# Moving the items of an attention stage to other tiles, and turning v in two halves

## The chip, the core and the metric

One core of a Trainium2 chip runs the whole program. TensorE (PE) multiplies, ScalarE (ACT), VectorE (DVE) and GpSimd (POOL) do the rest, SyncE (SP) issues the DMAs. The metric is the device time of the core in microseconds. Three runs of the kernel before took 1928.24, 1930.61 and 1930.35 us; the median is 1930.35 us.

## What is computed

Two transformer layers over 1024 tokens of width 512: attention, feed-forward, attention, feed-forward, each between layer norms. The change lies in the second attention alone (layer 1): 32 query heads of width 128, and 8 heads of k and v, each shared by 4 query heads.

```python
q = (hidden_states @ w_q).reshape(B, S, Hkv, g, D)
k = (hidden_states @ w_k).reshape(B, S, Hkv, D)
v = (hidden_states @ w_v).reshape(B, S, Hkv, D)
scores = jnp.einsum('bqhgd,bkhd->bhgqk', q, k) * scale
scores = jnp.where(causal, scores, -jnp.inf)
probs = jax.nn.softmax(scores.astype(jnp.float32), axis=-1).astype(q.dtype)
attn = jnp.einsum('bhgqk,bkhd->bqhgd', probs, v)
return attn.reshape(B, S, Hq * D) @ w_o
```

## The kernel before, in words

`attention` (L887) runs a loop over the 8 k/v heads, called groups here. A group has 4 query heads, and each query head is two units: an even unit takes the query blocks 0, 1, 6, 7 (of 128 tokens each), an odd unit the blocks 2, 3, 4, 5. A unit is walked in tiles `kb` of 128 keys, 8 in an even unit and 6 in an odd one. For each tile TensorE transposes the probabilities of up to four blocks into one of two banks (L1519), ScalarE copies the bank as the high part `pt_h` (L1281), VectorE subtracts to get the low part `pt_l` (L1378), and two tiles later (`LAG`) TensorE multiplies v with both parts (`times_v`, L1487). The high and low parts make up for the reduced precision of the fast matmul: every product is three matmuls, high by high, high by low and low by high (`three`, L383). The transposes of a tile wait until `pt_l` of the tile two before is done, since that frees their bank.

Between the tiles stand the items, which prepare what later units need. `steps` (L917) says which item stands at which tile of which unit; all engines walk the same list, in order, so it is the order written out by hand that sets the work of each engine. Within one tile TensorE issues the items first, then the transposes, then the value product. The body of the loop is units 2 to 9: units 8 and 9 are units 0 and 1 of the next group, and the scores are made two units ahead. The items:

- `S` (v, b): scores of block b of unit v, 1024, 896, 256 and 128 keys wide in an even unit, 768, 640, 512 and 384 in an odd one. VectorE adds the mask and takes the minimum (L1323), which frees the slot, and ScalarE takes the exponential (L1243). VectorE inverts the sums at tile 0 of the next unit (L1360) and GpSimd scales the probabilities (L1169).
- `Q`, `K`: projections of q and k, 24 matmuls of 512 columns each. ScalarE takes the high part (L1238), VectorE the low part (L1316); the latter frees the slot.
- `VT`: v projected transposed, in two items of 512 tokens and 12 matmuls each; VectorE copies each to `vt` (L1335). `V`: 8 transposes of `vt` (L1444), then the high and the low part over 1024 columns. The first value product of unit 8 waits for the low part.
- `W`: a quarter of the output projection of two heads, 12 matmuls; VectorE adds it to `acc` (L1353), which frees the slot.

Every item's result goes into one of two slots of PSUM in turn (`slot_of`, L1039). So an item waits until VectorE has read the item two before it (`vacant`). VectorE works its list in order, items of kind S and V ahead of the tile's `pt_l`, all others behind it; ScalarE puts an exponential one tile late, and ahead of the tile's high part where the tile has a projection (`LONG`, L915). At tile 1 of each unit VectorE also takes the low part of the last unit's output (`low_out`, L1366), behind `pt_l`.

The places before are these two lines and the ones that the diff removes:

```python
S_AT = ((1, 3, 5, 6), (0, 1, 3, 4)) if one else ((0, 2, 4, 6), (0, 1, 3, 4))
for b, t in zip((3, 2, 1, 0), S_AT[u % 2]): out[t].append(("S", v, b))
```

`one` is true: the branches for layer 0 inside this function aren't used, layer 0 has a function of its own.

Of the kernel before, what the change touches and what calls it, by code (L numbers as in the profile page):

```python
# [13 lines left out]
F32 = mybir.dt.float32  # L14
# [3 lines left out]
ALU = mybir.AluOpType  # L18
# [3 lines left out]
P = 128  # L22
# [864 lines left out]
def attention(core, name, layer, consts, acc, xh, xl, io):  # L887
# [22 lines left out]

    S_AT = ((1, 3, 5, 6), (0, 1, 3, 4)) if one else ((0, 2, 4, 6), (0, 1, 3, 4))

# [4 lines left out]
    def steps(u, has_next):  # L917

        v = u + AHEAD
        out = [[] for _ in range(KBS[u % 2])]  # L920
        if v < UNITS or has_next:
            for b, t in zip((3, 2, 1, 0), S_AT[u % 2]):
                out[t].append(("S", v, b))
        j = (u + 3) // 2
        if one and u % 2 and (j < GH or has_next):
            out[2].append(("Q", j))
        if one and u == UNITS - 3 and has_next:
            out[5].append(("K", GH))
        if one and u == UNITS - 2 and has_next:
            out[2].append(("VT", 0))  # L930
            out[4].append(("VT", 1))
        if one and u == UNITS:
            out[2].append(("V", GH))
        if one and u in (UNITS // 2, UNITS):
            for c, t in enumerate((3, 4, 6, 7)):
                out[t].append(("W", (4 if u == UNITS else 0) + c))
        if not one and u in (UNITS - 1, UNITS):
            out[2].append(("R", u - (UNITS - 1)))
        if not one and u == UNITS + 1:
            for c, t in enumerate((1, 2, 4, 5)):  # L940
                out[t].append(("W", 4 + c))
        return out
# [11 lines left out]

    start = [("K", 0), ("VT", 0), ("VT", 1), ("Q", 0), ("V", GH), ("Q", 1)] if one else []
    start += [("S", u, b) for u in range(AHEAD) for b in (3, 2, 1, 0)]
# [10 lines left out]
    with core.stage(name) as sb:  # L967
# [57 lines left out]
        OUTS = UNITS if one else 2  # L1025
        HIS = 2 + GH

# [42 lines left out]
        with nc.Block() as block:  # L1070
# [54 lines left out]
            def _(pool):  # L1125
# [12 lines left out]
                def prepare(g, what, j, count, place):  # L1138

                    if what == "kv":  # L1140
                        pool.wait_ge(kv_loaded, g * 32 + (32 * j + 32))
                        if j:
                            pool.wait_ge(slot_full, full_before(g, ("VT", 1), ("VT", 1)))
                        split(wkv_raw[:, :, :], wkvh[:, :, :], wkvl[:, :, :], count, kv_split)
                    elif what == "q":
                        pool.wait_ge(q_loaded[j % 2], g * 32 + (j // 2) * 16 + 16)
                        if place is place_start and j == 2:
                            pool.wait_ge(slot_full, full(0, place_start[("Q", 0)]))
                        elif j > 2:
                            pool.wait_ge(slot_full, q_used(g, j))  # L1150
                        split(wq_raw[:, j % 2, :, :], wqh[:, j % 2, :, :], wql[:, j % 2, :, :], count, q_split)
                    else:
                        pool.wait_ge(wo_loaded[j % 2], g * 32 + (j // 2) * 16 + 16)

                        pool.wait_ge(slot_full, full(g, place_turn[("W", 3)]) if j >= 2 else g * N + (N + N0))
                        split(wo_raw[:, j % 2, :], wo_h[:, j % 2, :], wo_l[:, j % 2, :], count, wo_split)
# [78 lines left out]
            def _(act):  # L1235
# [10 lines left out]
                def item(g, place, it):  # L1246
# [5 lines left out]
                    elif it[0] == "V":  # L1252
                        high(g, n, 1, vh[:, :, :].rearrange("p b n -> p (b n)"), 1.0)
                    elif it[0] == "Q":
                        high(g, n, 2, qh[:, it[1] % 2, :], -DH1 ** -0.5)
                    elif it[0] == "R":
                        s = it[1]
                        act.wait_ge(out_scaled, g * OUTS + (s + 1 + 2))
                        act.activation(out_view(at_h, 0, s), bank_view(scaled, s), ACT.Copy).then_inc(out_hi, 1)
# [8 lines left out]
                def unit(g, place, has_next, u):  # L1268
                    late = []
                    for kb, its in enumerate(steps(u, has_next)):  # L1270
                        for it in its:
                            if it[0] == "V":
                                item(g, place, it)
                        if any(it[0] in LONG for it in its):
# [7 lines left out]
                        if one and kb == LAG - 1 and u:  # L1282
                            high_out(g, place, u - 1)
                        for it in [it for it in its if it[0] in "KQ"] + late:
                            item(g, place, it)
# [19 lines left out]
            def _(dve):  # L1305
# [20 lines left out]
                def item(g, place, it, his):  # L1326
# [6 lines left out]
                    elif it[0] == "VT":  # L1333
                        dve.wait_ge(slot_full, full(g, n))
                        dve.tensor_copy(vt[:, it[1] * HALF:(it[1] + 1) * HALF], slot_of(n)[:, 0:HALF]).then_inc(slot_free, 1)  # L1335
                    elif it[0] == "V":
                        low_part(g, n, his + 1, vh[:, :, :].rearrange("p b n -> p (b n)"),
                                 vl[:, :, :].rearrange("p b n -> p (b n)"), 1.0)
                    elif it[0] == "Q":
# [29 lines left out]
                def unit(g, place, has_next, u, his):  # L1369

                    for kb, its in enumerate(steps(u, has_next)):
                        for it in its:
                            if it[0] in "SV":
                                item(g, place, it, g * HIS + his)
                                his += it[0] == "V"
                        n, c = first_tile[u] + kb, tile_col(u, kb)
# [8 lines left out]
                        for it in its:  # L1385
                            if it[0] not in "SV":
                                item(g, place, it, g * HIS + his)
                                his += it[0] in ("K", "Q")
                    return his
# [21 lines left out]
            def _(pe):  # L1411
# [11 lines left out]
                def item(g, place, it):  # L1423
# [6 lines left out]
                    elif it[0] == "VT":  # L1430
                        cols = slice(it[1] * HALF, (it[1] + 1) * HALF)
                        mm = products(pe, out[:, 0:HALF], [pr for k in range(KT) for pr in three(
                            wkvh[:, k, P:2 * P], wkvl[:, k, P:2 * P], xh[:, k, cols], xl[:, k, cols])])
                    elif it[0] == "R":
# [6 lines left out]
                    elif it[0] == "V":  # L1441
                        pe.wait_ge(slot_free, read(g, place[("VT", 1)]))
                        for b in range(TB):
                            mm = pe.transpose(out[:, b * P:(b + 1) * P], vt[:, b * P:(b + 1) * P], ident[:, :])  # L1444
                    elif it[0] == "Q":
# [41 lines left out]
                def times_v(g, place, u, kb):  # L1487
                    n, j, s, c = first_tile[u] + kb, u // 2 % GH, u % 2, tile_col(u, kb)
                    pe.wait_ge(pt_lo, g * TURN + (n + 1 + 2))
                    if kb == 0 and one and u == UNITS:  # L1490
                        pe.wait_ge(slot_free, read(g, place_turn[("V", GH)]))
                    if kb == 0 and one and place is place_start:
                        pe.wait_ge(slot_free, read(g, place_start[("V", GH)]))
                    if kb == 0 and one:
# [845 lines left out]
```

## Time and profile before

| | |
|---|---|
| median of three runs | 1930.35 us |
| the profiled execution: time, span | 1928.96 us, 1927.2 us |
| mean granted TensorE clock over the span | 0.951 of full speed |
| TensorE (PE) busy | 1703.8 us, 88% of the span |
| VectorE, ScalarE, GpSimd busy | 55%, 41%, 33% |
| DMA | 13.2% of the 16 engines' span |

The layer-1 attention takes the stretch from about 720 us to 1810 us of the span. The page's idle time in front of a group of instructions is what the engine lost waiting for the releaser named behind the arrow. A matmul's end is modelled: in a stream the next one starts some time before it, so the spacing of the starts is what a matmul costs, and the idle time in a row counts from the modelled end.

### The profile page before, as it was taken

What the parts mean: (1) busy time and instruction counts of PE and PEld (TensorE: products, weight loads), DVE (VectorE), ACT (ScalarE), POOL (GpSimd) and SP (SyncE); (2) the same over time, 40 slices, a digit from 0 to 9 for tenths busy, and PEclk for the clock granted to TensorE, in tenths of its full rate; (3) what the DMA queues carried; (4) which work ended last, traced back from release to release, by engine and by line L of the source; (5) the groups of instructions that cost most, each with busy time, mean ns of one, the idle gap of its engine ahead of it and who ended that gap; (6) DMA issues with size and microseconds to landing.
All of it is one profiled execution on the core that took longest, in us unless ns stands there. A gap on an engine that the chain in (4) does not pass through costs nothing. (4 is left out here: it accounts for less than half of the span.)

```text
span 1927.2 us, 28065 instructions
## 1 busy us (share of the span) xinstructions
PE 1703.8 (88%) x8922; PEld 1326.4 (69%) x8922; DVE 1060.8 (55%) x2304; ACT 794.7 (41%) x1756; POOL 639.7 (33%) x622
## 2 busy tenths in 40 slices
PE   4979999857999928999999999999999999999675
PEld 3845555544777716877887877878778778878553
DVE  4477777374555463645545645555555455555644
ACT  3137777632222232533533444444445335334331
POOL 3023222333332232532532543433334425323401
PEclk9979999987999959999999999999999999999878
DMA  3621211122112021000000010000000000000212
GB/s 111 147 46 40 37 19 19 31 71 59 45 33 72 0 65 39 23 6 28 22 5 28 22 33 0 27 27 5 22 27 22 5 27 22 16 0 12 81 41 87
DMA packets 69897, 68.63 MB, mean 36 GB/s; under 512 B 10549, under 2 KB 47047, under 8 KB 69818
## 3 DMA queue, kind: packets, MB, share of 16 engines
q1 hardware_dynamic: 69832, 67.82, 13.2%
q8 instruction: 34, 0.56, 0.1%
q14 instruction: 31, 0.25, 0.0%
HBM read 53.75 MB, written 13.63 MB: 35 GB/s over the span
## 5 line engine op out<-in xcount | busy, mean ns | idle before, releaser
L1169 POOL TENSOR_TENSOR a_probs<-a_probs,a_rinv 128x128 f32<-128x128 f32 (+7 forms) x256 | 285.7, 1148 | 629.2 <-DVE a_rinv L1360 629.2
L1378 DVE TENSOR_TENSOR a_pt_l<-bank,a_pt_h 128x256 fp32r<-128x256 f32 (+1 forms) x448 | 222.5, 499 | 405.5 <-ACT a_pt_h L1281 401.4
L1281 ACT ACTIVATE a_pt_h<-bank 128x256 fp32r<-128x256 f32 (+1 forms) x448 | 199.3, 445 | 566.6 <-PE bank L1519 566.1
L1323 DVE CUSTOM_DVE_ANT_0 a_probs<-slot,mask 128x1024 f32<-128x1024 f32 (+7 forms) x256 | 192.9, 754 | 66.6 <-PE slot L379 59.8
L828 DVE CUSTOM_DVE_ANT_0 a_junk<-slot,mask 128x128 f32<-128x128 f32 (+7 forms) x256 | 181.2, 752 | 58.3 <-PE slot L850 56.7
L1519 PE MATMUL bank<-ident,a_probs 128*128 128x128 f32 x1152 | 202.3, 276 | 6.6 <-POOL a_probs L1169 5.4
L1243 ACT ACTIVATE a_probs<-a_probs,a_low 128x1024 f32<-128x1024 f32 (+7 forms) x256 | 197.5, 774 | 23.7 <-DVE a_low L1323 22.8
L379 PE MATMUL bank<-a_pt_h,a_vh 128*128 128x256 f32 (+1 forms) x448 | 178.1, 398 | 15.6 <-DVE a_vl L1316 15.6
L812 ACT ACTIVATE a_pt<-bank 128x512 f32<-128x512 f32 (+3 forms) x384 | 161.1, 498 | 56.1 <-PE bank L877 53.7
L379 PE MATMUL slot<-a_kh,a_qh 128*128 128x512 f32 (+3 forms) x384 | 138.1, 360 | 37.4 <-DVE a_ql L1316 14.1
L1519 PEld LDWEIGHTS bank<-ident,a_probs 128*128 128x128 f32 x1152 | 143.6, 141 | 36.6 <-POOL a_probs L1169 6.2
L379 PE MATMUL bank<-a_pt_h,a_vl 128*128 128x256 f32 (+1 forms) x448 | 143.6, 321 | 0.0
L379 PE MATMUL bank<-a_pt_l,a_vh 128*128 128x256 f32 (+1 forms) x448 | 143.3, 320 | 0.0
L379 PE MATMUL slot<-a_kh,a_ql 128*128 128x512 f32 (+3 forms) x384 | 135.3, 352 | 0.0
L379 PE MATMUL slot<-a_kl,a_qh 128*128 128x512 f32 (+3 forms) x384 | 134.1, 349 | 0.0
L379 PEld LDWEIGHTS slot<-a_kh,a_qh 128*128 128x128 f32 x384 | 73.1, 190 | 65.8 <-DVE a_ql L1316 27.5
L379 PE MATMUL slot<-a_wo_h,a_at_h 128*128 128x512 f32 x256 | 102.8, 401 | 1.5 <-DVE a_at_l L1366 1.5
L379 PE MATMUL slot<-xh,a_wqh 128*128 128x512 f32 x256 | 102.3, 400 | 1.5 <-DVE a_ql L1316 1.5
L379 PE MATMUL slot<-a_wo_l,a_at_h 128*128 128x512 f32 x256 | 101.2, 395 | 0.0
L379 PE MATMUL slot<-a_wo_h,a_at_l 128*128 128x512 f32 x256 | 101.0, 395 | 0.0
L379 PEld LDWEIGHTS bank<-a_pt_h,a_vh 128*128 128x128 f32 x448 | 85.5, 191 | 21.4 <-issue 17.3
L379 PE MATMUL slot<-xl,a_wqh 128*128 128x512 f32 x256 | 100.2, 391 | 0.0
(286 smaller groups left out, 3618.1 us busy)
## 6 DMA issues: line engine op xcount, KB each, us to landing
wq_raw<-in_L_attn_w_q SPq DMA_DIRECT2D x32, 256.0 KB, 6.1
a_wo_raw<-in_L_attn_w_o SPq DMA_DIRECT2D x32, 256.0 KB
f_raw<-in_L_ffn_qweight_gu SPq DMA_DIRECT2D x80, 64.0 KB, 2.3
s_x_in<-x_after SPq DMA_DIRECT2D x4, 1024.0 KB, 5.6
a_q_stack<-q_parts SPq DMA_DIRECT2D x30, 128.0 KB
f_raw<-in_L_ffn_qweight_down SPq DMA_DIRECT2D x10, 256.0 KB, 3.3
q_first<-q_parts SPq DMA_DIRECT2D x18, 128.0 KB, 4.7
acc<-in_L_attn_resid SPq DMA_DIRECT2D x2, 1024.0 KB, 5.4
```

The lines of the kernel that those rows point to most:

```text
L379: mm = pe.matmul(out, w, m, start=start and n == 0, stop=stop and n == len(pairs) - 1)
L812: act.activation(pt[n % PT][:, j, 0:w], ring_bank(it)[:, 0:w], ACT.Exp, scale=-1.0).then_inc(ring_free, 1)
L828: dve.tensor_tensor_reduce(junk[:, s_home[n][0] * HALF:s_home[n][0] * HALF + w], score_bank(n, 0, w), mask[:, T - w:T], 1.0, 3e38, ALU.add ...
L1169: pool.tensor_tensor(block_of(u, b), block_of(u, b), rinv[:, u % NB, b:b + 1].to_broadcast([P, width(u, b)]), ALU.mult).then_inc(norm_done, 1)
L1243: act.activation(block_of(u, b), block_of(u, b), ACT.Exp, bias=low[:, i, b:b + 1], scale=-1.0, accum_out=sums[:, i, b:b + 1]).then_inc(exp ...
L1281: act.activation(pt_h[:, n % 4, c:HALF], tbank[n % 2][:, c:HALF], ACT.Copy).then_inc(pt_hi, 1)
L1323: dve.tensor_tensor_reduce(block_of(u, b), slot_of(n)[:, 0:w], mask[:, T - w:T], 1.0, 3e38, ALU.add, ALU.min, low[:, i, b:b + 1]).then_inc ...
L1378: dve.tensor_tensor(pt_l[:, n % 4, c:HALF], tbank[n % 2][:, c:HALF], pt_h[:, n % 4, c:HALF].bitcast(F32), ALU.subtract).then_inc(pt_lo, 1)
L1519: t = pe.transpose(tbank[n % 2][:, b * P:(b + 1) * P], block_of(u, b)[:, kb * P:(kb + 1) * P], ident[:, :])
```

## The change

Scores of units 4 and 8 move to tiles 0 to 3, those of unit 5 to tiles 0 and 1 (two each), and the last score of the other odd units from tile 4 to tile 5. The output projection moves to tiles 4 to 7. In unit 5, k moves from tile 5 to tile 2 and q from tile 2 to tile 3. v is projected in one item of 24 matmuls and 1024 columns at tile 4 of unit 6 (before: two at tiles 2 and 4). Its 8 transposes become two items of 4, at tiles 0 and 3 of unit 8 (before: one at tile 2), each with a high and a low part of 512 columns; the value products of unit 8 wait for the first half at tile 0 and for the second at tile 4. VectorE takes the low parts of v behind the tile's `pt_l`, ScalarE its high parts behind the tile's `pt_h`. At the start the same items come as K, VT, Q, V, V, Q.

```diff
-    S_AT = ((1, 3, 5, 6), (0, 1, 3, 4)) if one else ((0, 2, 4, 6), (0, 1, 3, 4))
+    def scores_at(u):
+        if not one:
+            return ((0, 2, 4, 6), (0, 1, 3, 4))[u % 2]
+        if u in (UNITS // 2, UNITS):
+            return 0, 1, 2, 3
+        if u == UNITS - 3:
+            return 0, 0, 1, 1
+        return ((1, 3, 5, 6), (0, 1, 3, 5))[u % 2]
...
         if one and u % 2 and (j < GH or has_next):
-            out[2].append(("Q", j))
+            out[3 if u == UNITS - 3 else 2].append(("Q", j))
         if one and u == UNITS - 3 and has_next:
-            out[5].append(("K", GH))
+            out[2].append(("K", GH))
         if one and u == UNITS - 2 and has_next:
-            out[2].append(("VT", 0))
-            out[4].append(("VT", 1))
+            out[4].append(("VT", 0))
         if one and u == UNITS:
-            out[2].append(("V", GH))
+            out[0].append(("V", 0))
+            out[3].append(("V", 1))
         if one and u in (UNITS // 2, UNITS):
-            for c, t in enumerate((3, 4, 6, 7)):
+            for c, t in enumerate((4, 5, 6, 7)):
                 out[t].append(("W", (4 if u == UNITS else 0) + c))
...
-    start = [("K", 0), ("VT", 0), ("VT", 1), ("Q", 0), ("V", GH), ("Q", 1)] if one else []
+    start = [("K", 0), ("VT", 0), ("Q", 0), ("V", 0), ("V", 1), ("Q", 1)] if one else []
...
                     elif it[0] == "V":
-                        high(g, n, 1, vh[:, :, :].rearrange("p b n -> p (b n)"), 1.0)
+                        act.wait_ge(slot_full, full(g, n))
+                        part = slice(4 * it[1], 4 * it[1] + 4)
+                        act.activation(vh[:, part, :].rearrange("p b n -> p (b n)"), slot_of(n)[:, 0:HALF], ACT.Copy).then_inc(hi_done, 1)
...
-                        dve.tensor_copy(vt[:, it[1] * HALF:(it[1] + 1) * HALF], slot_of(n)[:, 0:HALF]).then_inc(slot_free, 1)
+                        dve.tensor_copy(vt[:, :], slot_of(n)[:, :]).then_inc(slot_free, 1)
...
-                            if it[0] in "SV":
+                            if it[0] == "S":
                                 item(g, place, it, g * HIS + his)
...
                     elif it[0] == "VT":
-                        cols = slice(it[1] * HALF, (it[1] + 1) * HALF)
-                        mm = products(pe, out[:, 0:HALF], [pr for k in range(KT) for pr in three(
-                            wkvh[:, k, P:2 * P], wkvl[:, k, P:2 * P], xh[:, k, cols], xl[:, k, cols])])
+                        mm = project(out, lambda k: wkvh[:, k, P:2 * P], lambda k: wkvl[:, k, P:2 * P])
...
-                        pe.wait_ge(slot_free, read(g, place[("VT", 1)]))
-                        for b in range(TB):
-                            mm = pe.transpose(out[:, b * P:(b + 1) * P], vt[:, b * P:(b + 1) * P], ident[:, :])
+                        pe.wait_ge(slot_free, read(g, place[("VT", 0)]))
+                        for b in range(4):
+                            a = 4 * it[1] + b
+                            mm = pe.transpose(out[:, b * P:(b + 1) * P], vt[:, a * P:(a + 1) * P], ident[:, :])
...
-                    if kb == 0 and one and u == UNITS:
-                        pe.wait_ge(slot_free, read(g, place_turn[("V", GH)]))
+                    if kb in (0, 4) and one and u == UNITS:
+                        pe.wait_ge(slot_free, read(g, place_turn[("V", kb // 4)]))
```

The counts of the waits on `hi_done` follow (seven high parts a group instead of six), and so do the waits at the start and of the k/v weights.

## Rows read from the trace of the kernel before

**Rows 1.** Busy time by engine in one group, then TensorE clock, DMA share, GB/s.
```profile
1037.00:1174.00 137.00, 129.20 (x708) 109.22 (x708) 73.39 (x156) 57.99 (x136) 53.86 (x50) 0.99 0.07 19
```

**Rows 2.** Waits of TensorE in seven groups: us in total, times, longest.
```profile
PE bank L379 <- DVE a_vl L1316: 15.6, 7, 2.2
PE slot L379 <- DVE a_ql L1316: 12.3, 28, 0.4
PE slot L379 <- DVE acc L1353: 11.0, 14, 0.9
PE slot L379 <- DVE a_kl L1316: 8.6, 7, 1.2
PE slot L379 <- DVE a_vt L1335: 1.8, 7, 0.3
```

**Rows 3.** TensorE in order of time around v: start us, us, instruction, [idle, releaser].
```profile
891.14 0.50 PE L379 MATMUL bank<-a_pt_h,a_vh 128*128 128x512 f32 x1 [2.23 <-DVE a_vl L1316]
1027.07 0.50 PE L379 MATMUL bank<-a_pt_h,a_vh 128*128 128x512 f32 x1 [2.23 <-DVE a_vl L1316]
1157.80 1.06 PE L1444 MATMUL slot<-ident,a_vt 128*128 128x128 f32 x8
1161.31 0.50 PE L379 MATMUL bank<-a_pt_h,a_vh 128*128 128x512 f32 x1 [2.23 <-DVE a_vl L1316]
1702.87 0.50 PE L379 MATMUL bank<-a_pt_h,a_vh 128*128 128x512 f32 x1 [2.23 <-DVE a_vl L1316]
```

**Rows 4.** TensorE in stretches: us, busy, granted clock, DMA share, GB/s.
```profile
1162.00:1165.00 3.00, 3.00 (x10) 0.50 0.00 0
1127.00:1130.00 3.00, 3.00 (x18) 1.00 0.00 0
```

**Rows 5.** All engines in order of time in unit 3, behind q.
```profile
1077.54 0.60 PE L1519 MATMUL bank<-ident,a_probs 128*128 128x128 f32 x4
1079.72 1.22 DVE L1316 SCALAR_TENSOR_TENSOR a_ql<-slot,a_qh 128x1024 fp32r<-128x1024 f32 x1 [0.23 <-ACT a_qh L1238]
1080.17 0.40 PE L379 MATMUL bank<-a_pt_h,a_vl 128*128 128x512 f32 x1
1081.00 0.45 PE L379 MATMUL slot<-a_kh,a_qh 128*128 128x384 f32 x1 [0.43 <-DVE a_ql L1316]
1081.47 0.55 DVE L1378 TENSOR_TENSOR a_pt_l<-bank,a_pt_h 128x384 fp32r<-128x384 f32 x1
1082.55 0.27 PE L1519 MATMUL bank<-ident,a_probs 128*128 128x128 f32 x1
```

**Rows 6.** In order of time, behind the v projection and the last output projection.
```profile
1136.85 0.38 PE L1519 MATMUL bank<-ident,a_probs 128*128 128x128 f32 x2
1138.03 0.68 DVE L1335 COPY a_vt<-slot 128x512 f32<-128x512 f32 x1
1180.09 0.27 PE L1519 MATMUL bank<-ident,a_probs 128*128 128x128 f32 x1
1180.92 1.21 DVE L1353 TENSOR_TENSOR acc<-acc,slot 128x1024 f32<-128x1024 f32 x1
```

**Rows 7.** VectorE by shape, seven groups: count, busy us, mean ns, idle before.
```profile
L1378 DVE TENSOR_TENSOR a_pt_l<-bank,a_pt_h 128x512 fp32r<-128x512 f32 x112 | 77.3, 690 | 160.4 <-ACT a_pt_h L1281 157.4
L1366 DVE TENSOR_TENSOR a_at_l<-bank,a_at_h 128x512 fp32r<-128x512 f32 x56 | 38.1, 680 | 0.0
L1323 DVE CUSTOM_DVE_ANT_0 a_probs<-slot,mask 128x1024 f32<-128x1024 f32 x28 | 34.3, 1224 | 18.7 <-PE slot L379 18.7
L1323 DVE CUSTOM_DVE_ANT_0 a_probs<-slot,mask 128x896 f32<-128x896 f32 x29 | 31.7, 1091 | 26.8 <-PE slot L379 25.2
L1378 DVE TENSOR_TENSOR a_pt_l<-bank,a_pt_h 128x384 fp32r<-128x384 f32 x56 | 30.9, 553 | 0.0
L1323 DVE CUSTOM_DVE_ANT_0 a_probs<-slot,mask 128x256 f32<-128x256 f32 x29 | 12.1, 416 | 0.0
```

More of the change, by code:

```diff
@@ L921, in steps @@
         if v < UNITS or has_next:
-            for b, t in zip((3, 2, 1, 0), S_AT[u % 2]):
+            for b, t in zip((3, 2, 1, 0), scores_at(u)):
                 out[t].append(("S", v, b))
@@ L1025, in attention @@
         OUTS = UNITS if one else 2
-        HIS = 2 + GH
+        HIS = 3 + GH
         W_FIRST = [("kv", 0), ("q", 0), ("q", 1), ("q", 2)]
@@ L1142, in prepare @@
                         if j:
-                            pool.wait_ge(slot_full, full_before(g, ("VT", 1), ("VT", 1)))
+                            pool.wait_ge(slot_full, full_before(g, ("VT", 0), ("VT", 0)))
                         split(wkv_raw[:, :, :], wkvh[:, :, :], wkvl[:, :, :], count, kv_split)
@@ L1270, in unit @@
                     for kb, its in enumerate(steps(u, has_next)):
-                        for it in its:
-                            if it[0] == "V":
-                                item(g, place, it)
                         if any(it[0] in LONG for it in its):
@@ L1283, in unit @@
                             high_out(g, place, u - 1)
-                        for it in [it for it in its if it[0] in "KQ"] + late:
+                        for it in [it for it in its if it[0] in "KQV"] + late:
                             item(g, place, it)
@@ L1334, in item @@
                         dve.wait_ge(slot_full, full(g, n))
-                        dve.tensor_copy(vt[:, it[1] * HALF:(it[1] + 1) * HALF], slot_of(n)[:, 0:HALF]).then_inc(slot_free, 1)
+                        dve.tensor_copy(vt[:, :], slot_of(n)[:, :]).then_inc(slot_free, 1)
                     elif it[0] == "V":
-                        low_part(g, n, his + 1, vh[:, :, :].rearrange("p b n -> p (b n)"),
-                                 vl[:, :, :].rearrange("p b n -> p (b n)"), 1.0)
+                        part = slice(4 * it[1], 4 * it[1] + 4)
+                        dve.wait_ge(hi_done, his + 1)
+                        dve.tensor_tensor(vl[:, part, :].rearrange("p b n -> p (b n)"), slot_of(n)[:, 0:HALF],
+                                          vh[:, part, :].rearrange("p b n -> p (b n)").bitcast(F32), ALU.subtract).then_inc(slot_free, 1)
                     elif it[0] == "Q":
@@ L1372, in unit @@
                         for it in its:
-                            if it[0] in "SV":
+                            if it[0] == "S":
                                 item(g, place, it, g * HIS + his)
-                                his += it[0] == "V"
                         n, c = first_tile[u] + kb, tile_col(u, kb)
@@ L1385, in unit @@
                         for it in its:
-                            if it[0] not in "SV":
+                            if it[0] != "S":
                                 item(g, place, it, g * HIS + his)
-                                his += it[0] in ("K", "Q")
+                                his += it[0] in ("K", "Q", "V")
                     return his
@@ L1489, in times_v @@
                     pe.wait_ge(pt_lo, g * TURN + (n + 1 + 2))
-                    if kb == 0 and one and u == UNITS:
-                        pe.wait_ge(slot_free, read(g, place_turn[("V", GH)]))
-                    if kb == 0 and one and place is place_start:
-                        pe.wait_ge(slot_free, read(g, place_start[("V", GH)]))
+                    if kb in (0, 4) and one and u == UNITS:
+                        pe.wait_ge(slot_free, read(g, place_turn[("V", kb // 4)]))
+                    if kb in (0, 4) and one and place is place_start:
+                        pe.wait_ge(slot_free, read(g, place_start[("V", kb // 4)]))
                     if kb == 0 and one:
```

## The prediction

> **What bounds the kernel now.** First the page's busy shares, then the busy time by stretch: TensorE is busy for 129.2 of 137 us in a piece a little longer than one group [rows 1], so this stage is bound by TensorE, and the rest of the question is what holds it in the remaining 7.8 us. The waits say it: low part of v, low part of q, `acc`, low part of k and copy of `vt`, 15.6 + 12.3 + 11.0 + 8.6 + 1.8 = 49.3 us over seven groups [rows 2]. All are waits of an item, or of the value product, for VectorE to have read a slot. GpSimd, half idle, and the DMA, at a 0.07 share, are far behind [rows 1].
>
> Then the timeline, for what a wait really costs. Matmuls of 512 columns start 0.23 us apart, so the work behind the one at 1080.17 could have started at 1080.40; it started at 1081.00, 0.60 us later, with 0.43 shown as idle [rows 5]. The shown idle leaves out 0.17 us. The first matmul behind a wait takes 0.1 longer (0.50 us [rows 3] against 0.40 [rows 5]). So a wait costs its idle time and 0.27 us. For one group, from the means of [rows 2]: q 4 x (0.44 + 0.27) = 2.8; `acc` 2 x (0.79 + 0.27) = 2.1; k 1.5; v 2.5; `vt` 0.5. Together 9.4 us.
>
> The wait for v costs more than that. From 1162 to 1165, just behind it, the granted clock is 0.50, the 1.2 GHz level; behind the wait for k, 1.23 us long, it is 1.00 [rows 4]. From 1027.07 to 1161.31, a group without such a fall, 134.24 us pass; the six groups from 891.14 to 1702.87 take 811.73, which is 6.3 us more than six times 134.24 [rows 3]. I count this as four falls at 1.6 us.
>
> **The change part by part.** TensorE's work stays the same to the matmul: v's 24 matmuls in one item instead of 12 and 12, 8 transposes in two fours. What changes is where it waits. I follow each moved item against VectorE's list: the matmuls by their spacing (0.23 us for 512 columns, in proportion below), VectorE by its durations, less the 0.08 by which neighbours overlap, and 0.06 from VectorE's end to TensorE (1080.94 to 1081.00 [rows 5]).
>
> *Units 3, 7, 9* (last score to tile 5). The score no longer stands at 1081.00. The transposes and the value product of tile 4 (0.92 us) go ahead of it, so TensorE reaches it at 1081.32, and q's low part ended at 1080.94: no wait. Late next are the transposes of tile 5: they need `pt_l` of tile 3, at 1082.02 [rows 5], and TensorE is there at 1081.85. Cost 0.3 each, for 0.7 before. Bounds: 0 (VectorE a little earlier) and 0.7 (the wait only changes its name).
>
> *Units 4 and 8, output projection to tiles 4 to 7.* The two waits for `acc` go: between two projections stand now only transposes and a value product, and a projection lasts 2.7 us against `pt_l` and `acc`, 1.6. The scores at tiles 0 to 3 instead wait for minima of 1.22 and 1.09 us [rows 7], while TensorE has about 2 us a tile. In unit 4 I get 0.15 for the first projection, which needs the slot of the 256-column score, whose minimum stands behind `low_out`. Bounds 0 and 0.5 (one 256-column minimum, [rows 7]).
>
> *Unit 5.* Its second score stands right behind the first, and needs the slot of unit 4's last projection. The `acc` add of that slot ends 2.04 us behind the start of tile 7's transposes (1180.09 to 1182.13 [rows 6]); TensorE needs 1.5 us (value product, first score). Cost 0.7; bounds 0.4 and 1.1 (as the `acc` waits before). k at tile 2 has its low part 5.5 us (all of q) before anyone asks: the 1.5 us go. It is also asked for some 10 us earlier; its weights on GpSimd come from unit 4, whose four output projections lie between, and cost nothing; their DMA is older still. Late next is what stands behind q at tile 3: q's low part ends 3.4 us behind q's last matmul (1077.54 to 1080.94 [rows 5]), 3.2 here with the smaller `pt_h` ahead of it, then comes `pt_l` of tile 4, to 3.6. The first transposes of unit 6 want its bank at 2.6. Cost 1.05; bounds 0.6 and 2.2 (0.7 and 1.5, what q and k cost this unit before). The score behind these waited for k or q; it no longer does.
>
> *v in one item.* The copy to `vt` becomes 1024 columns: 1.21 us by `acc`'s row, for 0.68 before, and the score at tile 6 waits for it: copy started 1.18 us behind tile 4's transposes [rows 6], so the slot is free at 2.45, against 1.5 for TensorE. Cost 1.0 for 0.5 before; bounds 0.5 and 1.5.
>
> *v in two halves.* The first value product of unit 8 has its half by then: the 2.5 us and the falls of the clock go. What is late next is the ring: the first half's low part (0.69 as the 512-column `pt_l`, [rows 7]) is queued on VectorE behind the 1024-column minimum, `pt_l` and the inversion, and the 256-column score wants its slot: 0.3. Behind that low part VectorE has the 896-column minimum, `pt_l` (384), `low_out` and the 256-column minimum, which frees the slot for the second half. From the end of the first score these eight sum to some 5.7 us (1.22, 0.69, 0.17, 0.69, 1.09, 0.55, 0.68, 0.42, less overlaps, plus 0.35 and the two reads of accumulators); TensorE is there at 4.8. Cost 1.0, together 1.3; bounds 0.3 and 2.5 (the whole wait as before). Splitting the passes costs ScalarE and VectorE some 0.2 us each, hidden: tile 4's value product wants the second half only two projections later.
>
> Sum for one group: 0.9 + 0.15 + 0.7 + 1.05 + 1.0 + 1.3 = 5.1, for 9.4. Seven groups: 30 us. The falls of the clock: 6.3. Start: q's second head waits behind the second half of v, +0.6 (one 512-column low part). First and last groups, which have no v: q once each and `acc`, less unit 5: -0.9. Together 36.6 us. The profiled execution took 1928.96 (span 1927.2): 1892.4. It lies 1.4 below the median shown, so on its scale **1893.8 us**.
>
> **The clock and a rule.** The row shows the clock at 0.50 behind eight transposes and 2.23 us idle, and at 1.00 behind 1.23 us idle without them [rows 3, 4]. I put the fall down to the long idle time, and no wait in the sum is over 1.1 us.
>
> The Trainium skill ("TensorE: Matmul & The Clock Gate", Part 4, PE-mode transpose) says that transposes don't count as busy for the clock the way matmuls do. By it the transposes have their part in the falls, and they stay, now twice in unit 8, the second time with a wait ahead; no row separates them from the idle time.
>
> **Rivals.**
> 1. *The clock still falls at v.* Four transposes, a wait of 0.9 ahead of them, and two more behind. For: v is where it falls now [rows 4]. Against: in the groups from 1027.07 it didn't fall with the same wait [rows 3], so it is a near thing, and the idle time more than halves. Four falls return 6.3: 1900.
> 2. *The new waits at their upper ends.* VectorE's list is longer behind each moved item than I follow it, and every wait only changes its name: 3 x 0.7 + 0.5 + 1.1 + 2.2 + 1.5 + 2.5 = 9.9 a group, nothing gained but the falls, 6.3 less 7 x 0.5: 1927.5, so the change doesn't do what it moves for. For: the same two slots and the same VectorE passes stay, and in each unit a wait is left. Against: the margins by which q, k and `acc` are cleared come from rows. Half-way, 7.7 us a group, would be 1912.
> 3. *The new waits at their lower ends*, 0 + 0 + 0.4 + 0.6 + 0.5 + 0.3 = 1.8: 7 x 3.3 less again, 1871. For: ScalarE and VectorE catch up in the long projections. Against: four of my terms are sums of durations with 0.5 to 1 us to spare.
> 4. *Slower: the clock falls at the new waits.* Units 5, 6 and 8 hold five waits in stretches of transposes and short matmuls. One mechanism, 1.6 us each fall: it takes back the 30 us from three falls a group (7 x 3 x 1.6 = 34); with all five it is 56 against 30, some 1956. For: the fall comes in just such a place now. Against: the wait for k, in the same sort of place, kept the full clock [rows 4].
>
> **How the numbers follow.** The forecast as worked out, 1885 to 1905 with the single terms off by a third: 0.62. Rival 1: 0.12, inside. Rival 3 and what lies towards it: 0.10. Rival 2: half-way 0.07, at its end 0.05. Rival 4: 0.04. A measurement of this kernel tells 0.2%, 3.9 us, from no change. Faster: 0.62 + 0.12 + 0.10 + 0.07 = 0.91; the same 0.05; slower 0.04. The range takes in the half-way case of rival 2 and half of the way to rival 3: 1881 to 1912.
>
> **What the new profile would show.** Waits of TensorE for `a_vl` in front of a value product gone; for `a_kl` gone; for `a_ql` gone in the loop. In their place: `a_pt_l` in front of transposes (tile 5 behind q, 0.2 us; unit 6 behind unit 5, about 1 us), `acc` once a group at 0.4 or so idle, `a_vt` at 0.8, and `a_low` in front of v's second transposes at 0.8. From one group to the next some 130.0 us for 134.24, with no 0.50 in the granted clock behind v. The forecast is wrong if the group takes over 132 us or under 128, or if the time of the stage before or behind moves.

## The result, and the profile after

| | us | ratio to the kernel before, 95% interval |
|---|---|---|
| before, four runs | 1930.48 (1928.24 to 1931.09) | |
| after, four runs | 1895.82 (1891.14 to 1898.52) | 0.9818 [0.9801, 0.9836] |
| predicted | 1893.8 (1881 to 1912) | |

The kernel after is 1.8% faster, 2.0 us off the forecast. Its profiled execution took 1898.52 us, the longest of the four. From the page of the kernel after, the span and the first lines of the busy times (us, share of the span, instructions):

```profile
span 1896.8 us, 28103 instructions
PE 1698.3 (90%) x8922; PEld 1323.8 (70%) x8922; DVE 1057.6 (56%) x2304; ACT 797.5 (42%) x1764; POOL 643.2 (34%) x622
```

TensorE makes the same 8922 matmuls and transposes. Its busy time over the span is 5.5 us less than before. From the first transposes of the stage to its last value product it is 6.9 us less (979.2 for 986.1), which fits the falls of the clock that are gone there (6.3 in the forecast). The other 25 us of the 30.4 that the span lost are idle time. The same stretch length as in [rows 1], a little over a group, TensorE alone (us, busy, granted clock, DMA share, GB/s), and two short stretches behind v's first and second transposes (1150.00 and 1155.88), for [rows 4]:

```profile
1037.00:1174.00 137.00, 133.97 (x750) 1.00 0.07 19
1151.00:1154.00 3.00, 2.75 (x20) 1.00 0.00 0
1158.00:1161.00 3.00, 3.00 (x17) 1.00 0.00 0
```

133.97 of 137 us are busy, for 129.20, at the full clock throughout. The waits of TensorE from 770 to 1770, which takes in the seven groups and the last one, for [rows 2] (us in total, times, longest):

```profile
PE bank L1526 <- DVE a_pt_l L1386: 8.3, 11, 1.4
PE slot L379 <- DVE a_vt L1342: 5.5, 7, 0.8
...
PE slot L1451 <- DVE a_low L1330: 3.8, 7, 0.5
PE slot L379 <- DVE acc L1362: 3.3, 8, 0.4
PE slot L379 <- DVE a_low L1330: 1.7, 7, 0.2
```

The waits for `a_vl`, `a_ql` and `a_kl` are gone from the loop; `acc` has shrunk from 11.0 to 2.9 us in the seven groups (the eighth wait is the last group's); `a_pt_l` (6.0 in the seven groups), `a_low` and a longer `a_vt` have come. One of each, TensorE in order of time, for [rows 3] and [rows 5]:

```profile
946.75 0.34 PE L379 MATMUL slot<-a_kl,a_qh 128*128 128x384 f32 x1
946.92 0.33 PE L379 MATMUL slot<-a_kh,a_ql 128*128 128x384 f32 x1
947.34 0.33 PE L1526 MATMUL bank<-ident,a_probs 128*128 128x128 f32 x1
947.42 0.42 PE L379 MATMUL bank<-a_pt_h,a_vh 128*128 128x384 f32 x1
969.43 0.51 PE L379 MATMUL slot<-a_kh,a_qh 128*128 128x512 f32 x1 [0.41 <-DVE acc L1362]
989.13 0.66 PE L1526 MATMUL bank<-ident,a_probs 128*128 128x128 f32 x4 [0.84 <-DVE a_pt_l L1386]
1002.85 0.33 PE L379 MATMUL slot<-a_kh,a_qh 128*128 128x128 f32 x1 [0.78 <-DVE a_vt L1342]
1020.04 0.60 PE L1451 MATMUL slot<-ident,a_vt 128*128 128x128 f32 x4
1025.91 0.66 PE L1451 MATMUL slot<-ident,a_vt 128*128 128x128 f32 x4 [0.54 <-DVE a_low L1330]
1151.64 0.50 PE L379 MATMUL slot<-a_kh,a_qh 128*128 128x512 f32 x1 [0.25 <-DVE a_low L1330]
1669.60 0.60 PE L1451 MATMUL slot<-ident,a_vt 128*128 128x128 f32 x4
```

From 1020.04 to 1669.60 five groups pass, 129.91 us each. In [rows 3] a group takes 135.29 on average and 134.24 without a fall of the clock.

Where the 30.4 us of the two profiles lie: from the first transposes of the stage to its last value product -34.7; the start of the stage +3.6; the stages ahead of it, whose code is unchanged, +2.7; what comes behind -2.0. The prediction calls a move of the stages ahead or behind a sign of being wrong. They differ about as much between the profiles of this case: over all twelve, the first k matmul stands at 721.2 to 724.7 us, and what follows the last value product takes 123.2 to 125.7. So nothing shows that the change moved them. The experiments below tell what of the rest belongs to it.

### The profile page after: what moved, and what is told of

Read it like the earlier page. It is cut to its first block and busy times, and to the rows that moved or that the text cites. A ratio compares the mean times of both kernels' runs of the same rounds, so it can differ in the third digit from the quotient of the medians.

```text
span 1896.8 us, 28103 instructions
## 1 busy us (share of the span) xinstructions
PE 1698.3 (90%) x8922; PEld 1323.8 (70%) x8922; DVE 1057.6 (56%) x2304; ACT 797.5 (42%) x1764; POOL 643.2 (34%) x622
## 5 line engine op out<-in xcount | busy, mean ns | idle before, releaser
L379 PE MATMUL slot<-a_kh,a_qh 128*128 128x512 f32 (+3 forms) x384 | 133.7, 348 | 12.7 <-DVE a_vt L1342 5.5
L379 PE MATMUL slot<-xh,a_wql 128*128 128x512 f32 x256 | 100.7, 393 | 0.0
```

The source lines that it names most:

```text
L379: mm = pe.matmul(out, w, m, start=start and n == 0, stop=stop and n == len(pairs) - 1)
```

## The experiments

Each ratio is against runs of the kernel before on the same chip.

**v alone, and all but v.** `v_alone` is the kernel after with scores, k, q and output projections at their old places; `all_but_v` is the kernel before with these at the new places.

```diff
# v_alone: kernel after, and
...
-        if u in (UNITS // 2, UNITS):
-            return 0, 1, 2, 3
-        if u == UNITS - 3:
-            return 0, 0, 1, 1
-        return ((1, 3, 5, 6), (0, 1, 3, 5))[u % 2]
+        return ((1, 3, 5, 6), (0, 1, 3, 4))[u % 2]
...
-            out[3 if u == UNITS - 3 else 2].append(("Q", j))
+            out[2].append(("Q", j))
...
-            out[2].append(("K", GH))
+            out[5].append(("K", GH))
...
-            for c, t in enumerate((4, 5, 6, 7)):
+            for c, t in enumerate((3, 4, 6, 7)):
```

> The kernel before with v's part of the change alone: v projected in one item at tile 4 of unit 6, turned in two halves at tiles 0 and 3 of unit 8; scores, k, q and output projection at their old places. Theory (each wait is worth its idle time and 0.27 us where it stands, and the fall of the clock belongs to the long wait for v): the 2.5 us wait for v goes in seven groups (-17.5) with the four falls (-6.3); the copy of vt is later by 0.5 (+3.7). But the output projection that now stands behind v's second half at tile 3 needs the slot of the 896-column score just ahead, whose minimum takes 1.1 us: a new wait of about 1.0 idle, +9. Start +1 to +2. Together about -10: 1920 us. Rival (v's part is worth what the whole wait for v was, wherever the scores stand): -17.5 - 6.3 + 3.7 + 1 = -19: 1911 us, and no new wait of an output projection.

> The change without v's part: scores, k, q and output projection at the new places, v in the two old projections at tiles 2 and 4 and one turn at tile 2. Theory: the waits for q go (4 x 0.7 x 7 = -20, and -1.4 in the first and last groups), acc twice a group becomes once (-15 + 5), the wait for k becomes one of 1.1 for pt_l (-10.5 + 7.3); the wait for v stays at 2.5 with its falls of the clock, and v's turn itself waits some 0.4 idle for the slot of the 896-column score (+5); last group +3 (transposes in unit 5 without projections to cover VectorE). Together about -27: 1903 us, with falls of the granted clock behind v. Rival (the places of the scores pay only together with v's halves, since both crowd VectorE in unit 8): v's wait grows by what unit 8 saves elsewhere, 2 to 3 us a group more: about 1920 us.

`v_alone`: 1927.23 us, 0.9993 [0.9982, 1.0005]: no difference, and both expectations missed. `all_but_v`: 1911.51, 0.9900 [0.9885, 0.9915], half-way between its two: its profile has six falls of the clock where the theory left four (3.2 us), and in units 3, 7 and 9 short waits for `pt_l` that the theory left out (0.27 each, 21 times, 5.7; see `odd_score_later`). By the medians the parts give 3 and 19 us, together 13 less than the whole. `v_alone`, TensorE in unit 8:

```profile
1025.39 0.60 PE L1444 MATMUL slot<-ident,a_vt 128*128 128x128 f32 x4
1026.97 0.49 PE L379 MATMUL slot<-a_wo_h,a_at_h 128*128 128x512 f32 x1 [0.98 <-DVE a_low L1323]
1031.89 0.50 PE L379 MATMUL slot<-a_wo_h,a_at_h 128*128 128x512 f32 x1 [1.16 <-DVE a_vl L1339]
```

With the output projections at tiles 3 and 4, right behind v's second half, the first waits for a score's minimum and the second for the slot in which v's second half lies. I had foreseen the first (1.0), not the second. By the prediction's rule the two cost 2.7 us a group, and the longer wait for `vt` 0.5 more: 3.2, for the wait for v (2.5) and the falls of the clock (6.3 over seven, 0.9 a group), of which the trace shows none in the loop. The group is 134.9 us for 135.29. So v in halves gives nothing here while the output projections stand right behind it. That moving them away is what makes the halves pay is read from these two waits; no run has v and the output projections moved without the scores. In `all_but_v` v's wait stands as it was, and the clock falls behind it (TensorE in order of time, and then its granted clock in a stretch):

```profile
1025.36 0.50 PE L379 MATMUL bank<-a_pt_h,a_vh 128*128 128x512 f32 x1 [2.23 <-DVE a_vl L1324]
```

```profile
1027.20:1028.60 1.40, 1.40 (x5) 0.50 0.00 0
```

It falls there in six of seven groups. From v to v, groups with a fall take 132.75 to 132.86 us, the one without 131.21: about 1.6 us each.

**Unit 5 alone.** `unit5_as_before` is the kernel after with unit 5 as it was.

```diff
-            return 0, 0, 1, 1
+            return 0, 1, 3, 4
...
-            out[3 if u == UNITS - 3 else 2].append(("Q", j))
+            out[2].append(("Q", j))
...
-            out[2].append(("K", GH))
+            out[5].append(("K", GH))
```

> The changed kernel with unit 5 as it was: scores at tiles 0, 1, 3, 4, q at tile 2, k at tile 5. Theory: unit 5 has then the waits for q (0.7) and k (1.5) again instead of those for acc (0.7) and pt_l (1.1): +0.4 a group, +3; the last group loses its waits for pt_l in unit 5 and a fall of the clock behind them (1.45 + 0.41 idle, some 1 us of half clock): -3. Together no change against the changed kernel: 1893 to 1898 us. Rival (moving k early is what cleared the wait for k, and it is worth that wait): +10, 1906 us.

1892.23 us, 0.9812 [0.9798, 0.9825]: level with the kernel after, as the theory has it. The group is 130.23 to 130.30 us, 0.36 longer; the last group gives it back. There unit 5 has no k and q, and the scores in two tiles leave `pt_l` late; the kernel after shows in that group, with the granted clock of the stretch behind it:

```profile
1756.76 0.44 PE L1526 MATMUL bank<-ident,a_probs 128*128 128x128 f32 x2 [1.45 <-DVE a_pt_l L1386]
1758.29 0.48 PE L1526 MATMUL bank<-ident,a_probs 128*128 128x128 f32 x1 [0.41 <-DVE a_pt_l L1386]
```

```profile
1758.00:1761.00 3.00, 2.71 (x11) 0.53 0.00 0
```

In the forecast unit 5 gains 2.2 (q and k) and pays 1.75 (`acc` and `pt_l`), 0.45 a group; 0.36 was measured. The trace of `unit5_as_before` has k's 1.22 and q's 0.44 of idle time back, and neither `acc` nor unit 6's `pt_l`.

**The last score of the odd units alone.** `odd_score_later` is the kernel before with one number changed.

```diff
-    S_AT = ((1, 3, 5, 6), (0, 1, 3, 4)) if one else ((0, 2, 4, 6), (0, 1, 3, 4))
+    S_AT = ((1, 3, 5, 6), (0, 1, 3, 5)) if one else ((0, 2, 4, 6), (0, 1, 3, 4))
```

> The kernel before with one place changed: the last score of the odd units at tile 5 instead of 4. Theory: all four waits for q in a group go and nothing takes their place: 4 x 0.7 x 7 = -20, and two more at the ends: 1909 us. Rival from the prediction (the transposes of tile 5 then wait for pt_l, 0.3 each): -11, 1919 us. Rival (the wait passes on whole to what stands behind): 1930 us.

1912.59 us, 0.9908 [0.9893, 0.9923], in time nearest to the theory. A group without a fall is 132.3 us for 134.24: 1.94 for four waits, where by the prediction's rule they cost 2.8. The rest is no row in the list of waits, but can be seen in the spacing above: the 384-column matmul at 946.92 should be followed 0.18 us later, as the one before it was; the transposes start 0.42 later (mostly 0.40 in `odd_score_later`). It is `pt_l` that they wait for: VectorE ended it at 947.28, 0.06 us before they start. Four such waits of 0.22 are 0.88, near the 0.86 that is missing. So something does take the place of the waits for q, as the first rival has it. The modelled end of the matmul in front (946.92 and 0.33) covers most of such a wait.

**What makes the clock fall.** `k_wait_longer` is the kernel before with a second pass of ScalarE ahead of k's high part, so that the wait for k grows; no transposes of v are near. `v_turned_fourfold` is the kernel after with each transpose of v made four times.

```diff
# k_wait_longer (the spare tile and its semaphore left out)
                     elif it[0] == "K":
+                        act.wait_ge(slot_full, full(g, n))
+                        act.activation(spare[:, :], slot_of(n)[:, :], ACT.Copy).then_inc(spared, 1)
                         high(g, n, 0, kh[:, :], 1.0)
# v_turned_fourfold
...
-                            mm = pe.transpose(...)
+                            for _ in range(4):
+                                mm = pe.transpose(...)
```

> The kernel before, with ScalarE copying k once more, to a spare tile, before it takes the high part: the wait for k in front of the next group's first score grows by one pass of 1024 columns, from 1.22 to some 2.2 us idle. No transposes of v stand there. Theory (the clock falls behind an idle time of this length): +0.95 x 7 = +6.6, and in about half of the groups or more the granted clock shows 0.50 behind the wait for k, 1.55 us each, +6 to +11: 1943 to 1948 us. Rival (the transposes of v ahead of the wait make the clock fall): no 0.50 behind the wait for k, +6.6 alone: 1937 us.

> The changed kernel with each transpose of v made four times: 16 transposes in a row in each half, with no wait added. Theory (idle time makes the clock fall, transposes alone do not): the matmuls behind v keep 1.00; 24 more transposes a group at 0.11 us, 2.7 x 7 = +19, and +3 at the start: 1917 us. Rival (transposes count for the clock as little as idle time): 0.5 us idle and 1.8 us of transposes in the second half are as long as the old wait for v, so the clock falls behind it in about half of the groups: +5 to +10 more, 1922 to 1928 us.

`k_wait_longer`: 1941.79 us, 1.0062 [1.0045, 1.0079], just under the theory's range. In three of seven groups (k at 995.53, 1132.29 and 1269.00) the clock falls behind k, where it stayed at 1.00 before ([rows 4] has one of the seven waits, the others are alike); behind the other four waits of the same 2.14 us it stays. Behind v it falls in four, as before. Three falls of 1.6 and seven waits longer by 0.92 are 11.2 us; 12.1 were measured. One of the waits, and two stretches behind k:

```profile
995.53 0.50 PE L379 MATMUL slot<-a_kh,a_qh 128*128 128x512 f32 x1 [2.14 <-DVE a_kl L1320]
```

```profile
996.60:999.00 2.40, 2.40 (x10) 0.50 0.00 0
1132.90:1135.00 2.10, 2.10 (x8) 0.50 0.00 0
```

`v_turned_fourfold`: 1910.50 us, 0.9900 [0.9884, 0.9917]. Sixteen transposes in a row, the second time behind a wait, and the full clock behind them:

```profile
1020.89 1.91 PE L1452 MATMUL slot<-ident,a_vt 128*128 128x128 f32 x16
1027.72 1.97 PE L1452 MATMUL slot<-ident,a_vt 128*128 128x128 f32 x16 [0.59 <-DVE a_low L1330]
```

```profile
1030.00:1033.00 3.00, 3.00 (x15) 1.00 0.00 0
1034.00:1037.00 3.00, 3.00 (x17) 1.00 0.00 0
```

None of the seven groups has a fall, and from v to v they take 132.1 to 132.2 us, 2.3 more than in the kernel after: 24 transposes at 0.11 us, less the wait of 0.25 us in front of the next score, which they cover. The theory's 1917 was 6 too high, for it left that wait in and put 3 us more at the start, which took no longer (44.55 for 45.04). So in these runs a fall comes behind idle time without any transposes of v, and doesn't come behind their transposes with little idle time. Whether transposes next to a long wait add something is not shown.

**A better placement.** `v_under_q` puts unit 5's scores at tiles 0, 1, 1, 2 (in the last group where they were before the change), its k and q and v's second half one tile later each, and v's projection at the last tile of unit 5, five tiles earlier; `v_under_q_scores_first` also orders the start so that the scores come ahead of v; `v_parts_ahead` also has ScalarE and VectorE make v's parts ahead of the tile's `pt_h` and `pt_l`; `after_v_parts_ahead` is the kernel after with that order alone.

```diff
# v_under_q: kernel after, and
-            return 0, 0, 1, 1
+            return (0, 1, 1, 2) if has_next else (0, 1, 3, 4)
...
-            out[3 if u == UNITS - 3 else 2].append(("Q", j))
+            out[4 if u == UNITS - 3 else 2].append(("Q", j))
...
-            out[2].append(("K", GH))
-        if one and u == UNITS - 2 and has_next:
-            out[4].append(("VT", 0))
+            out[3].append(("K", GH))
+            out[5].append(("VT", 0))
...
-            out[3].append(("V", 1))
+            out[4].append(("V", 1))
# v_under_q_scores_first: besides (the first inversion, which moves too, left out)
-    start = [("K", 0), ("VT", 0), ("Q", 0), ("V", 0), ("V", 1), ("Q", 1)] if one else []
+    start = [("K", 0), ("Q", 0), ("VT", 0)] if one else []
     start += [("S", u, b) for u in range(AHEAD) for b in (3, 2, 1, 0)]
+    start += [("V", 0), ("Q", 1), ("V", 1)] if one else []
# v_parts_ahead: besides, on VectorE (on ScalarE likewise, ahead of pt_h; the counts left out)
-                            if it[0] == "S":
+                            if it[0] in "SV":
```

> The changed kernel with the waits that are left covered: scores of unit 5 at tiles 0, 1, 1, 2, k at 3, q at 4 and v's projection at tile 5 of unit 5, so that 5.5 us of matmuls stand behind q; v's second half at tile 4 of unit 8, ahead of the output projection; in the last group unit 5's scores at 0, 1, 3, 4. Theory (each wait left is worth its idle time and 0.27): acc 0.68, pt_l 1.1, vt 1.05 and v's second half 0.8 go, 3.6 us a group, 25 in all, and 3 in the last group: 1867 us; a group takes 126.3 us. Rival (VectorE's list passes them on again, as it passed on the waits for q and k in unit 5): half of it, 1880 us.

> The kernel before this one, and at the start the scores of units 0 and 1 directly behind k, the first q and v's projection; v's halves and the second q behind the scores, and the first sums inverted as soon as unit 0 is through. Theory: the first transposes wait 5.4 us for GpSimd's scaling while TensorE idles, and the second q and v can be made in that time; 45.0 us from the first projection to the first transposes become some 34 to 36 (four projections, the scores, v, and what the clock takes at the start), less one new wait of 1.7 for the second q: -7 to -9 against the kernel before: 1859 us. Rival (GpSimd's scaling comes as late as before, since it waits for the exponentials that follow q's low part): -2, 1865 us.

> The kernel v_under_q_scores_first with one order changed: in unit 8, ScalarE makes the high part of a half of v ahead of that tile's pt_h, and VectorE the low part ahead of that tile's pt_l, as the kernel before did; in v_under_q_scores_first they stand behind them, and so behind the output projection's first two blocks. Theory: the next output projection waits for the slot that v's second half holds, and only because the low part is made late. Then its wait for a_vl (9.3 us over 7 groups, 1.34 each) goes with its 0.27 us around it: 7 x 1.6 = 11.3 us less than v_under_q_scores_first, about 1862 us, group 127.0 us. The wait of 0.25 us in front of the scores for a_low stays. Rival: pt_l of the tile, now behind two more operations of some 0.5 us each, comes late for TensorE, and its value product waits for about as much as the output projection did: the time stays at 1872 to 1875 us, group 128.6 us, with a wait for a_pt_l in unit 8.

> The kernel after with that same order of v's parts (ahead of the tile's pt_h and pt_l) and all places as in the kernel after. There no output projection waits for a_vl: v's second half stands a tile ahead of the first output projection. Theory: the order costs or gives only where a wait shows it, so 1893 to 1897 us, group within 0.3 us of 129.9. Rival: the parts ahead delay pt_l in tiles 0 and 3 of unit 8, and TensorE waits there: 0.5 to 1 us a group, 1899 to 1903 us.

| | us | ratio | group, us |
|---|---|---|---|
| `v_under_q` | 1883.22 | 0.9757 [0.9741, 0.9773] | 128.65 |
| `v_under_q_scores_first` | 1873.48 | 0.9708 [0.9692, 0.9724] | 128.63 |
| `v_parts_ahead` | 1860.20 | 0.9642 [0.9626, 0.9658] | 127.01 |
| `after_v_parts_ahead` | 1894.59 | 0.9813 [0.9797, 0.9829] | 129.87 |

The theory of `v_under_q` missed by 16 us, the rival by 3: `acc`, `pt_l` and `vt` went, but the second output projection now waited for the slot of v's second half. `v_under_q_scores_first` gave 9.7 us more (7 to 9 were expected), all at the start (45.04 to 35.13 us from the first k matmul to the first transposes). Its waits over the groups, then those of `v_parts_ahead`:

```profile
PE slot L379 <- DVE a_vl L1346: 9.3, 7, 1.3
PE slot L379 <- DVE a_low L1330: 1.7, 7, 0.3
```

```profile
PE slot L379 <- DVE a_low L1333: 1.7, 7, 0.3
```

The order of v's parts takes out that wait: the group is 1.62 us shorter, for a shown idle time of 1.33 (9.3 us over seven), and comes to the 127.0 expected. In the kernel after, where no output projection waits for v, the same order changes nothing (0.1% less, inside the intervals). `v_parts_ahead` beats the kernel after by 36 us and has one shown wait left in a group. Of its 13.3 us on `v_under_q_scores_first`, 11.3 are the groups; its profile also has a start of 33.68 us for 35.13, with the early rise of the clock that is told of below.

## Why the prediction was right

**What a wait costs.** "A wait costs its idle time and 0.27 us" held where one wait was taken away and nothing came for it: 1.62 for 1.33, 0.29 more.

**The terms, a group each, by shown idle plus 0.27:**

| step | predicted | measured |
|---|---|---|
| units 3, 7, 9: tile 5 waits for `pt_l` | 0.3 each | 0.22 to 0.24 each by the spacing (0.40 to 0.42 for 0.18), 0.05 by the slower transposes |
| unit 4: first output projection | 0.15 | none shown |
| unit 5: `acc` | 0.7 | 0.41 + 0.27 = 0.68 |
| unit 6: `pt_l` | 1.05 | 0.84 + 0.27 = 1.11 |
| `vt` | 1.0 | 0.78 + 0.27 = 1.05 |
| v, the 256-column score behind the first half | 0.3 | none shown |
| unit 8, the 896-column score | nothing | 0.25 + 0.27 = 0.52 |
| v, the second half | 1.0 | 0.54 + 0.27 = 0.81 |
| sum | 5.1 | 5.0 |

The group came to 129.9 for a forecast of 130.0, and the falls of the clock at v went. Five terms are right in place and size, so the sum isn't right by chance in the main. One term is right by chance: the 256-column score doesn't wait for the low part of v's first half, which is done half a us before TensorE gets there (another wait has held TensorE up by about as much). That wait stands one score earlier (1151.64 in the rows above). The first half of v takes the slot between the first two scores, so the 896-column score needs the slot of the 1024-column one, and that score's minimum, which the prediction had covered by 2 us a tile, ends too late. The kernel after, VectorE and then the 256-column score:

```profile
1150.36 1.23 DVE L1330 CUSTOM_DVE_ANT_0 a_probs<-slot,mask 128x1024 f32<-128x1024 f32 x1 [1.46 <-PE slot L379]
1152.40 0.66 DVE L1346 TENSOR_TENSOR a_vl<-slot,a_vh 128x512 fp32r<-128x512 f32 x1
1153.58 0.33 PE L379 MATMUL slot<-a_kh,a_qh 128*128 128x256 f32 x1
```

So 0.3 foreseen and 0.52 found are two different waits, and that they are near is luck. Two sums of the prediction are slightly off: the eight durations behind v's second half come to 5.5 us with its own overlaps, not 5.7, and half-way to rival 2 is 7.5 us a group, not 7.7. Neither moves the forecast by more than 2 us.

**How near the total is.** For the profiled execution the forecast was 36.6 us less, and 30.4 came. Of the 6 us or so that are missing, 3.0 lie at the start, 2.8 between the first transposes and the first v and between the last v and the last value product (2.4 us gained there, 5.2 by the forecast), and 0.7 in the other stages; the six groups from v to v came as forecast, to 0.2. That the medians come within 2.0 us is in part luck: the profiled execution of the kernel after was its longest.

**The start, +0.6 predicted, +3.6 in the profile: a term too small.** From the first k matmul to the first transposes, in every profile of a kernel with the one order or the other of the first items:

| order of the start | clock in the first 4 us 0.63 or 0.64 | 0.50 |
|---|---|---|
| as before | 41.44 | 42.85, 42.85 |
| as after | 42.04, 42.26 | 45.04, 45.04, 45.07 |

(`k_wait_longer` and `v_turned_fourfold` change the start itself and stand outside; they took 43.76 and 44.55.) With the clock up early the order costs 0.6 to 0.8 us, as predicted. With the clock up late, which the old order has too, it costs 2.2: TensorE waits 1.94 us for q's low part ahead of v's second transposes, for 1.50 at most in the old order, and the clock, once up, falls again behind it. In order of time, the windows of the kernel after and then of `unit5_as_before`, which has the same start (us, then each engine's busy time and instructions, TensorE first; granted clock, DMA share, GB/s):

```profile
725.00:730.00 5.00, 5.00 (x13) 3.85 (x13) 0.42 (x1) 0.00 (x0) 3.22 (x4) 0.50 0.22 63
745.00:750.00 5.00, 3.37 (x12) 2.63 (x13) 2.52 (x3) 1.40 (x3) 1.29 (x2) 0.79 0.45 145
```

```profile
725.00:730.00 5.00, 5.00 (x23) 4.09 (x22) 0.00 (x0) 0.71 (x1) 0.81 (x1) 0.99 0.36 104
745.00:750.00 5.00, 5.00 (x24) 4.08 (x22) 0.00 (x0) 0.96 (x1) 0.00 (x0) 1.00 0.62 186
```

So the two profiled executions differ in more than the change: the one of before had the early rise. Between two with the late rise the start gives +2.2 instead of +3.6. Why the rise comes early or late is open. In the new order the late rise costs 3.0 us (45.04 for 42.04), so it can be a part of the scatter of the kernel after (7 us over four runs); that is not shown, for one execution of it was profiled.

**What was missed.** The last group: the prediction gave unit 5 its two scores a tile and saw its VectorE list only where k and q stand behind. Without them the wait for `pt_l` is 1.45, and in this profile the clock falls behind it. By 0.27 a wait and 1.6 for a fall that is up to 4 us, once, and `unit5_as_before`, whose group is 0.36 longer (2.5 over seven), has the same time as the kernel after.

**The rivals.** Rival 1 (the clock still falls at v) is out: none in seven groups. The rule that the section on the clock cites, of the Trainium skill ("TensorE: Matmul & The Clock Gate", Part 4, PE-mode transpose), that transposes don't count as busy for the clock as matmuls do, is not borne out by `v_turned_fourfold`: 16 in a row, 1.97 us with 0.59 idle ahead, were followed by 1.00 in all seven groups. Rival 4 happened once, in the last group: a fall behind a new wait. Rival 2's upper ends were not reached in the loop by any term; it is what happened in `v_alone`, where each gain changed its name.

## What to carry to other kernels

In a ring of two slots, ask of each moved item who wants the slot after it, and when the reader gets to it in its own list: here v in halves gave nothing while the output projections stood right behind it, and the reader's order (v's parts ahead of the tile's) was worth 1.6 us a group only where someone waited for it. Follow the reader's list with measured durations term by term; it foretold five of the six new waits to some 0.2 us each (the sixth was overlooked: with one more item in the ring a score wants another slot than before), but only in the group for which the list was written out, so the first and the last group want a list of their own. And a wait of TensorE of about 2 us can cost more than itself, through the clock.

## What was not expected of the hardware

- The clock's fall is no sure event. Behind v's 2.23 us idle it came in four of seven groups of the kernel before and of `k_wait_longer`, in six in `all_but_v` and in three in `odd_score_later`; behind k's 2.14 in three of seven; behind 1.94 at the start in three of five profiles, those in which the clock had also risen late. It didn't come behind any single wait of up to 1.34 us in the loop. Behind 1.45 and 0.41 us, 1.5 us apart in the last group, it came in two of four profiles (the kernel after and `after_v_parts_ahead`, not `all_but_v` and `v_turned_fourfold`).
- The list of waits leaves out short ones: 0.24 us between a 384-column matmul and the transposes behind it has no idle time in its row. The matmul's modelled end covers 0.15 of it (946.92 and 0.33), and the 0.09 left are not listed. Only the spacing of starts shows it.
